# Decoder block on eight cores: the feed-forward stage's second tile gets half of its taps from TensorE, its first tile is quantised during the second tile's attention, and all engine orders are laid anew

## The chip, the cores and the metric

The program runs on all 8 NeuronCores of one Trainium2 chip, one batch element on each core; the cores exchange nothing. The time of a run is the device time in microseconds of the slowest core. TensorE multiplies matrices (in the trace PE, and PEld for its weight loads), VectorE (DVE), ScalarE (ACT) and GpSimd (POOL) work elementwise, SyncE (SP) issues the transfers. Each engine runs its own list of instructions in order; engines wait for one another with semaphores.

## The reference, cut to what matters

A core computes, for 256 tokens of width 256: two Mamba layers (a selective scan over 512 channels with 16 states each), cross-attention with 16 heads over 256 context tokens, and a feed-forward stage; a layer norm follows each. The feed-forward stage is the part whose arithmetic the change moves:

```python
def act_quant(x):                      # per token
    scale = 127.0 / clip(max(abs(x), axis=-1), 1e-05)
    return clip(round(x * scale), -128, 127) / scale
h = bit_linear(x, w1)                  # 256 -> 1024 hidden channels, ternary weights
h = depthwise_conv1d(h.T, conv_w, conv_b).T   # 3 taps along the tokens, padding 1
h = silu(h)
return bit_linear(h, w2)               # 1024 -> 256, h quantised per token by act_quant
```

The three taps of a token need its neighbours; its scale needs the largest of its 1024 values.

## The kernel before, in words

The 256 tokens are two tiles of 128 (t = 0 and 1). The Mamba layers run as four visits v = 2*layer + tile; a visit has 16 units s (two states of two blocks of 128 channels). For each unit ScalarE makes decays (`unit_decay`), TensorE or GpSimd the inputs (`unit_input`), VectorE scans (`scan`, L1180), GpSimd multiplies with the C rows (`weigh`, L1518, a ring of three buffers) and TensorE adds up in PSUM (`add_unit`, L725). `gate` (L1189) ends a visit. After visit 2 tile 0 is complete, and its attention is interleaved with visit 3; after `gate 3` come the rest of tile 0's attention, tile 1's attention and the feed-forward stage.

Attention goes by 8 pairs of heads u: `scores` (L810, L813), `maximum` (L1283, DVE), `exps` (L1060, ACT), `turn_probs` (L822, eight 128x128 transposes for two pairs), `copy_probs` (L1069, ACT), `weigh_values` (L833, 4 matrix products with only 17 moving columns, 8 records in the trace). `normalise_o` (L1290, L1293) waits for all eight `weigh_values`; then `turn_o`, `copy_oT`, `project_o` (L850) and `add_o` (L1300) follow one another.

The feed-forward stage of tile t: `norm_2`, `quantise`, `turn_tokens` (L856, L860), `copy_tokens` (L1081, L1083), `linear_1` in two halves of four channel blocks (L871), `unscale` of each half into the tile `hidden` (L1341), `middle_tap` with bias on ScalarE (L1091), `outer_taps` on VectorE (L1353, L1357), each for c = 0 to 3 with two channel blocks, `silu_hidden` (L1101), and `largest` (L1366, L1370), the largest value over the channels on each partition. After both tiles `turn_largest` (L879), `scale_hidden`, `scale_rows` (L885), `quantise_hidden` of c = 0 to 3 over all 256 tokens (L1387, L1390), `linear_2` (L893) and, with sum and norm, `add_ffn` (L1396) to the end. A tile's last token needs the next tile's first, so `settled(0)` is tokens 0 to 126 and `settled(1)` 127 to 255.

What an engine does when is laid down by one list, ORDER, of 728 parts with their arguments; each engine goes through it and runs the parts that are its own. Its rows give no time; a part waits for its semaphores.

## Time and profile before

| what | us |
|---|---|
| runs of before: median (lowest to highest of 3) | 249.13 (247.24 to 249.47) |
| the profiled execution's own time | 249.07 |
| its slowest core (core 7): span | 247.4 |
| its other cores: span | 241.9 to 244.0 |
| busy on core 7: PE, DVE, ACT, POOL | 191.1, 169.8, 157.9, 146.6 |

The span is from a core's first to its last instruction; the run's time is the slowest core's span and 1.7 us around it. All times below count from the start of a core's span. On core 7 the Mamba visits fill the time to about 178, tile 1's attention goes from 183 to 216 and what follows to 247.4 is the feed-forward stage.

### The profile page before, as it was taken

The page shows a single profiled execution, that of the slowest core. Times are in us where ns is not written, and L with a number is a line of the kernel's source. Part 1 is how long each engine was busy: PE and PEld are TensorE (multiplying, and loading weights), DVE is VectorE, ACT ScalarE, POOL GpSimd, SP SyncE. Part 2 cuts the span into 40 slices and gives each one's busy share as a digit, 9 for nine tenths or more (in the row PEclk, how much of TensorE's full clock was granted, in tenths as well). Part 3 has the DMA queues.
Part 4 walks back from the last instruction along what each step waited for, and adds up shares of the span by engine and source line. Part 5 has one row for each costly group of instructions (what it writes and reads, how often), then busy time and mean ns, then how long its engine had stood idle before and what let it go on. Part 6 is the DMA issues. An engine that isn't in the chain of part 4 may idle for free.

```text
span 247.4 us, 3555 instructions; the slowest of 8 cores (241.9 to 247.4 us)
## 1 busy us (share of the span) xinstructions
PE 191.1 (77%) x1146; PEld 155.0 (63%) x1146; DVE 169.8 (69%) x261; ACT 157.9 (64%) x429; POOL 146.6 (59%) x168
## 2 busy tenths in 40 slices
PE   0688499698798998789996887698999999731170
PEld 0575388486577977678874775566878789521030
DVE  2036999968987639889369498866552472689865
ACT  2357598996698789986976685259434773357100
POOL 5700269989999989999979889768712000000001
...
DMA packets 7142, 16.32 MB, mean 66 GB/s; under 512 B 690, under 2 KB 4658, under 8 KB 6484
## 3 DMA queue, kind: packets, MB, share of 16 engines
...
## 4 chain that ended last, share of the span: by engine, by line
PE 43%; POOL 15%; DVE 15%; ACT 14%; issue 8%; DMA 1%; POOLq 0%; SPq 0%; DVEq 0%; ACTq 0%
POOL weighted L1518 10%; PE y_ps L833 6%; PE u_ps L707 5%; PE y_ps L725 5%; ACT decay L1016 3%; PE bank L636 3%; POOL u_sb L1496 3%; ACT d_ps L1016 3%; PE bank L622 2%; PE bank L822 2%; DVE state L1180 2%; PE bank L810 2%; PE u_ps L893 2%; DVE state L1366 2%; PE y_ps L652 1%
## 5 line engine op out<-in xcount | busy, mean ns | idle before, releaser
L1518 POOL TENSOR_TENSOR weighted<-state,c_rows 128x512 f32<-128x512 f32 x64 | 82.6, 1312 | 11.3 <-PE y_ps L725 7.4
L1496 POOL TENSOR_TENSOR u_sb<-dtx,b_rows 128x512 f32<-128x512 f32 x32 | 43.3, 1365 | 20.0 <-DMA b_rows<-bc_rows_dram 17.2
L1180 DVE TENSOR_TENSOR_SCAN state<-decay,u_ps 128x512 f32<-128x512 f32 x32 | 38.5, 1203 | 15.2 <-PE u_ps L714 7.1
L1180 DVE TENSOR_TENSOR_SCAN state<-d_ps,u_sb 128x512 f32<-128x512 f32 x32 | 38.6, 1205 | 6.1 <-issue 3.6
L707 PE MATMUL u_ps<-b_diag,dtxT 128*128 128x256 f32 x128 | 40.2, 452 | 2.9 <-ACT dtxT L996 2.1
L725 PE MATMUL y_ps<-ident,weighted 128*128 128x128 f32 x256 | 38.9, 291 | 3.8 <-POOL weighted L1518 3.6
L1016 ACT ACTIVATE decay<-dt,negA 128x127 f32<-128x127 f32 x128 | 40.5, 389 | 1.0 <-DVE state L1180 0.6
L1532 POOL TENSOR_TENSOR ln_rstd<-ln_var,minus_half 128x1 f32<-128x1 f32 x8 | 4.7, 583 | 61.3 <-DVE ln_var L1237 61.3
L1016 ACT ACTIVATE d_ps<-dt,negA 128x127 f32<-128x127 f32 x128 | 39.3, 355 | 1.1 <-DVE state L1180 1.1
L725 PEld LDWEIGHTS y_ps<-ident,weighted 128*128 128x128 f32 x256 | 31.7, 153 | 9.1 <-POOL weighted L1518 6.3
L707 PEld LDWEIGHTS u_ps<-b_diag,dtxT 128*128 128x128 f32 x128 | 26.6, 225 | 8.2 <-ACT dtxT L996 3.0
L833 PEld LDWEIGHTS y_ps<-va,pT 128*128 128x128 f32 x128 | 17.3, 213 | 0.4
L833 PE MATMUL y_ps<-va,pT 128*128 128x17 f32 x128 | 17.1, 275 | 0.0
L636 PE MATMUL bank<-conv_in,conv_diag 128*128 128x128 f32 x128 | 15.0, 275 | 0.5 <-ACT conv_in L938 0.5
L636 PEld LDWEIGHTS bank<-conv_in,conv_diag 128*128 128x128 f32 x128 | 14.6, 192 | 0.9 <-issue 0.9
L1060 ACT ACTIVATE c_rows<-bank,negmax 128x256 f32<-128x256 f32 x20 | 8.1, 479 | 8.6 <-DVE negmax L1283 8.6
L1091 ACT ACTIVATE state<-state,taps 128x127 f32<-128x127 f32 (+1 forms) x16 | 6.6, 481 | 9.1 <-DVE state L1341 9.1
L1283 DVE TENSOR_REDUCE negmax<-bank 128x2 f32<-128x512 f32 x10 | 6.5, 685 | 6.4 <-PE bank L813 6.4
L622 PE MATMUL bank<-hT,w_in 128*128 128x128 f32 x64 | 9.4, 310 | 1.5 <-ACT hT L931 1.5
L622 PEld LDWEIGHTS bank<-hT,w_in 128*128 128x128 f32 x64 | 9.0, 223 | 2.3 <-ACT hT L931 1.9
L1200 DVE TENSOR_REDUCE abs_sum<-state 128x1 f32<-128x2048 f32 x2 | 4.6, 2282 | 7.7 <-DMA state<-in_ffn_w 7.7
L683 PE MATMUL bank<-ident,dtx 128*128 128x128 f32 x16 | 3.1, 324 | 6.9 <-DVE dtx L1161 6.9
...
## 6 DMA issues: line engine op xcount, KB each, us to landing
...
```

Of the source, the lines that this page charges most:

```text
L622: mm = pe.matmul(half_bank(half)[:, e % 2 * W:(e % 2 + 1) * W], w_in[layer(v)][:, k * E + e * P:k * E + (e + 1) * P], hT[:, k, :], start=( ...
L636: mm = pe.matmul(half_bank(half)[:, e % 2 * W:(e % 2 + 1) * W], conv_diag[:, e * CONV + c, :], conv_in[layer(v)][:, e, tile(v) * W + c:til ...
L707: mm = pe.matmul(u_ps[g % 2][:, e * 2 * W:(e + 1) * 2 * W], dtxT[v % 2][:, (chunk(s) + e) * P:(chunk(s) + e + 1) * P], b_diag[v % 2][:, 2 ...
L725: mm = pe.matmul(y_ps[v % 2][:, (chunk(s) + e) * P:(chunk(s) + e + 1) * P], weighted[g % RING][:, e, n, :], ident[:, :], start=False, stop ...
L833: mm = pe.matmul(y_ps[t][:, head * (DK + 1):(head + 1) * (DK + 1)], pT[i % AHEAD][:, h, k, :], va[:, k, head, :], start=(k == 0), stop=(k ...
L1016: a = nc.scalar.activation((decay if on_pe(s) else d_ps)[g // 2 % DECAYS][:, e, n, 1:], dt[v % 2][:, chunk(s) + e, 1:], ACT.Exp, scale=neg ...
L1060: a = nc.scalar.activation(probs[i % AHEAD][:, h, :], pair_bank(t, u)[:, h * L:(h + 1) * L], ACT.Exp, bias=negmax[i % AHEAD][:, h:h + 1])
L1091: nc.scalar.activation(y[:, e, at], hidden[:, e, at.start + 1:at.stop + 1], ACT.Identity, bias=taps[:, e, TAPS:TAPS + 1], scale=taps[:, e, ...
L1180: nc.vector.tensor_tensor_scan(state[:, slot(s), :, :].rearrange("p c l -> p (c l)"), (decay if on_pe(s) else d_ps)[g // 2 % DECAYS][:, :, ...
L1283: nc.vector.tensor_reduce(negmax[i % AHEAD][:, :], pair_bank(t, u)[:, :].rearrange("p (h l) -> p h l", h=2), AX.X, ALU.max, negate=True).t ...
L1496: nc.gpsimd.tensor_tensor(u_sb[g % 2][:, :, :, :], dtx[v % 2][:, chunk(s):chunk(s) + 2, :].unsqueeze(2).to_broadcast([P, 2, 2, W]), b_rows ...
L1518: nc.gpsimd.tensor_tensor(weighted[g % RING][:, :, :, :], state[:, slot(s), :, :].rearrange("p (e n) l -> p e n l", e=2), c_rows[v % 2][:, ...
```

## The change

Four things change.

1. In tile 1, `unscale`d blocks 0 to 3 are no longer filtered by `middle_tap` and `outer_taps`. A new part `tap(c)` on TensorE multiplies them with diagonal matrices of the three taps (12 f32 matrix products of 129 columns in all, into `d_bank`), and `silu_tapped(c)` on ScalarE applies bias and silu straight from PSUM. Blocks 4 to 7 keep their path. The diagonals (768 KB) are loaded into `conv_diag` after visit 3's convolution.
2. Tile 1's second `linear_1` half writes into the other tile's PSUM bank, so it need not wait until the first half is `unscale`d.
3. Tokens 0 to 126 get their scale on their own (`turn_largest 0`, `scale_first`, `scale_rows 0`) and are quantised by `quantise_hidden 0 0` and `0 1` ahead of tile 1's `unscale`. At the end only tokens 127 to 255 are quantised. `linear_2` has two parts of 8 products per tile pair in place of four of 4.
4. ORDER is a new list throughout, from the first visit on.

The core of the diff (the list ORDER left out):

```diff
+    ffn_diag = conv_diag[:, 0:KH // 2 * TAPS, :]
...
+    def h_bank(t, half):
+        return y_ps[0] if t == 0 else y_ps[1 - half]
...
+                if v == VISITS - 1:
+
+                    sp.wait_ge(conv_ready, 2 * VISITS)
+                    sp.dma_start(ffn_diag, d["ffn_diag"]).then_inc(tap_diag_loaded, 16)
...
-                after(pe, hidden_ready, 2 * t + half)
+                after(pe, hidden_ready, 2 * t if t else half)
+                if t and half:
+                    pe.wait_ge(scaled_ready, 2)
...
+            def tap(c):
+
+                pe.wait_ge(tap_diag_loaded, 32)
+                pe.wait_ge(pT_copied, PAIRS * TILES)
+                pe.wait_ge(hidden_ready, 2 * TILES - 1)
+                at = settled(TILES - 1)
+                n = at.stop - at.start
+                for e in (2 * c, 2 * c + 1):
+                    for k in range(TAPS):
+                        mm = pe.matmul(d_bank[c][:, e % 2 * n:(e % 2 + 1) * n], ffn_diag[:, e * TAPS + k, :],
+                                       hidden[:, e, at.start + k:at.stop + k], start=(k == 0), stop=(k == TAPS - 1))
+                mm.then_inc(tapped, 1)
...
-                pe.wait_ge(yq_ready, c + 1)
+                pe.wait_ge(yq_ready, TILES + c + 1)
                 for t in range(TILES):
-                    for e in (2 * c, 2 * c + 1):
+                    for e in range(c * KH // 2, (c + 1) * KH // 2):
...
+            def silu_tapped(c):
+
+                act.wait_ge(tapped, c + 1)
+                at = settled(TILES - 1)
+                n = at.stop - at.start
+                for e in (2 * c, 2 * c + 1):
+                    a = nc.scalar.activation(y[:, e, at], d_bank[c][:, e % 2 * n:(e % 2 + 1) * n], ACT.Silu,
+                                             bias=taps[:, e, TAPS:TAPS + 1])
+                if c:
+                    a.then_inc(silu_ready, 1)
...
+            def scale_first():
+
+                rows_of = slice(0, P - 1)
+                ve.wait_ge(amaxT_ready, 1)
+                nc.vector.tensor_reduce(amax[rows_of, 1, 0:1], y_ps[0][rows_of, 0:P], AX.X, ALU.max).then_inc(amax2_ready, 1)
+                ve.wait_ge(amax2_ready, 1)
+                nc.vector.tensor_scalar(amax[rows_of, 1, 0:1], amax[rows_of, 1, 0:1], TINY, 1.0 / LEVELS, ALU.max,
+                                        ALU.mult).then_inc(token_step[1], 1)
+                ve.wait_ge(token_step[1], 1)
+                nc.vector.reciprocal(scale[rows_of, 1, 0:1], amax[rows_of, 1, 0:1]).then_inc(scale2_ready, 1)
+                ve.wait_ge(scale2_ready, 1)
+                nc.vector.tensor_scalar(diag2[rows_of, 0, rows_of], ident[rows_of, rows_of], scale[rows_of, 1, 0:1], None,
+                                        ALU.mult).then_inc(diag2_ready, 1)
```

Where the list moves instructions, three places matter for what follows. Line numbers after the change are higher by 10 on TensorE and by 44 on VectorE.

TensorE in tile 1's attention, before, from the second group of scores' `project_o 0` (L850) on. L822 are `turn_probs`, L833 `weigh_values`, L856 and L860 `turn_tokens 0`, L871 `linear_1`, L841 `turn_o 1`:

```order
L850 MATMUL y_ps<-wq_wo,xc 128x256 x2
L822 MATMUL bank<-ident,c_rows 128x128 x4
L833 MATMUL y_ps<-va,pT 128x17 x8
L822 MATMUL u_ps<-ident,c_rows 128x128 x8
L822 MATMUL d_ps<-ident,c_rows 128x128 x8
L833 MATMUL y_ps<-va,pT 128x17 x8
L856 MATMUL y_ps<-sp_exp,ones 128x128
L860 MATMUL y_ps<-ident_b,zs 128x128 x2
L833 MATMUL y_ps<-va,pT 128x17 x8
L871 MATMUL y_ps<-sp_ln,ffn_wq 128x128 x8
L833 MATMUL y_ps<-va,pT 128x17 x4
L841 MATMUL y_ps<-ident,xc 128x128 x2
```

The same stretch after the change:

```order
L860 MATMUL y_ps<-wq_wo,xc 128x256 x2
L832 MATMUL bank<-ident,c_rows 128x128 x8
L832 MATMUL u_ps<-ident,c_rows 128x128 x8
L843 MATMUL y_ps<-va,pT 128x17 x12
L866 MATMUL y_ps<-sp_exp,ones 128x128
L870 MATMUL y_ps<-ident_b,zs 128x128 x2
L883 MATMUL y_ps<-sp_ln,ffn_wq 128x128 x8
L843 MATMUL y_ps<-va,pT 128x17 x4
L832 MATMUL d_ps<-ident,c_rows 128x128 x8
L883 MATMUL y_ps<-sp_ln,ffn_wq 128x128 x8
L843 MATMUL y_ps<-va,pT 128x17 x12
L851 MATMUL y_ps<-ident,xc 128x128 x2
```

The last two pairs' transposes (`d_ps`) stood ahead of `turn_tokens 0`, and now stand behind it and behind the first half of `linear_1`; both halves of `linear_1` now stand ahead of the last three `weigh_values`.

VectorE from tile 0's `quantise` (its last row is the first here) to `add_o 1`, after the change. Before, both maxima (L1327 here) stood ahead of `add_o 0`, and two of the four tap pairs (L1397, L1401) and the second `unscale` (L1385) behind `add_o 1` (L1344):

```order
L1374 TENSOR_SCALAR zs<-dt 128x256
L1327 TENSOR_REDUCE negmax<-d_ps 128x2 x2
L1381 MEMSET state 128x8
L1382 MEMSET state 128x8
L1385 TENSOR_TENSOR state<-y_ps,sp_exp 128x4x128
L1397 SCALAR_TENSOR_TENSOR state<-state,taps 128x127 x2
...
L1385 TENSOR_TENSOR state<-y_ps,sp_exp 128x4x128
L1334 RECIPROCAL recip<-y_ps 128x16
L1337 TENSOR_TENSOR xc<-y_ps,recip 128x256
L1397 SCALAR_TENSOR_TENSOR state<-state,taps 128x127 x2
...
L1344 TENSOR_TENSOR b_rows<-y_ps,b_rows 128x256
```

The maxima of the last two pairs now come after tile 0's whole norm and quantisation.

VectorE behind `add_o 1`, after the change: `largest 0` (L1410, L1414), `norm_2 1` (L1285), `scale_first` (L1420 to L1427), then `quantise 1`, of which the first row is shown:

```order
L1410 TENSOR_REDUCE state<-state 128x127 x2
L1414 TENSOR_TENSOR state<-state 128x127
L1285 TENSOR_SCALAR b_rows<-b_rows,ln_mean,ln_rstd 128x256
L1420 TENSOR_REDUCE amax<-y_ps 127x1
L1422 TENSOR_SCALAR amax<-amax 127x1
L1425 RECIPROCAL scale<-amax 127x1
L1427 TENSOR_SCALAR state<-ident,scale 127x127
L1364 TENSOR_REDUCE amax<-b_rows 128x1
```

Before, `norm_2 1` and `quantise 1` stood directly behind the second `unscale`, and `largest 0` between tile 1's two `unscale`s.

## Rows read from the trace of the kernel before

**Rows 1.** Two cores: span and mean granted TensorE clock.

```profile
core 0: 242.3 us, clock 0.867
core 7: 247.4 us, clock 0.849
```

**Rows 2.** Timeline of core 7's DVE, gates 2 and 3: start, length, instruction.

```profile
140.97 0.69 DVE L1189 TENSOR_TENSOR gated<-y_ps,zs 128x512 f32<-128x512 f32 x1 [0.53 <-PE y_ps L725]
...
177.61 0.69 DVE L1189 TENSOR_TENSOR gated<-y_ps,zs 128x512 f32<-128x512 f32 x1 [0.17 <-PE y_ps L725]
```

**Rows 3.** The same two gates on core 0.

```profile
139.63 0.69 DVE L1189 TENSOR_TENSOR gated<-y_ps,zs 128x512 f32<-128x512 f32 x1 [0.53 <-PE y_ps L725]
...
172.60 0.69 DVE L1189 TENSOR_TENSOR gated<-y_ps,zs 128x512 f32<-128x512 f32 x1 [0.44 <-PE y_ps L725]
```

**Rows 4.** Core 7, one stretch: busy time (instructions) of PE, PEld, DVE, ACT, POOL, granted clock.

```profile
154.00:170.00 16.00, 13.05 (x56) 9.13 (x56) 10.71 (x12) 7.70 (x23) 12.29 (x14) 0.68 0.00 0
```

**Rows 5.** The same view of core 7, from tile 1's attention on.

```profile
187.00:190.00 3.00, 3.00 (x16) 3.00 (x16) 0.01 (x1) 1.58 (x3) 0.73 (x1) 0.53 0.00 0
190.00:206.60 16.60, 16.13 (x132) 13.25 (x130) 8.71 (x24) 11.10 (x28) 0.55 (x1) 1.00 0.00 1
206.60:212.00 5.40, 4.89 (x30) 4.78 (x29) 1.06 (x3) 1.54 (x6) 0.00 (x0) 0.53 0.01 3
212.00:240.00 28.00, 10.82 (x49) 6.60 (x50) 23.27 (x66) 9.87 (x22) 0.55 (x1) 0.50 0.00 0
```

**Rows 6.** Timeline of core 7's POOL, visit 2's boundary.

```profile
91.37 7.61 POOL L1518 TENSOR_TENSOR weighted<-state,c_rows 128x512 f32<-128x512 f32 x6 [1.01 <-PE y_ps L725]
```

**Rows 7.** Timeline of core 7, tile 1's attention.

```profile
187.39 1.92 PE L822 MATMUL bank<-ident,c_rows 128*128 128x128 f32 x8
...
199.24 1.03 PE L850 MATMUL y_ps<-wq_wo,xc 128*128 128x256 f32 x4
...
201.09 1.59 ACT L1060 ACTIVATE c_rows<-d_ps,negmax 128x256 f32<-128x256 f32 x4
201.26 0.41 DVE L1300 TENSOR_TENSOR b_rows<-y_ps,b_rows 128x256 f32<-128x256 f32 x1
...
205.08 0.28 DVE L1330 TENSOR_SCALAR zs<-dt 128x256 bf16<-128x256 f32 x1
...
206.15 2.86 PE L833 MATMUL y_ps<-va,pT 128*128 128x17 f32 x16
...
209.66 1.83 PE L833 MATMUL y_ps<-va,pT 128*128 128x17 f32 x8
...
211.53 0.26 DVE L1290 RECIPROCAL recip<-y_ps 128x16 f32<-128x16 f32 x1 [0.86 <-PE y_ps L833]
```

**Rows 8.** Timeline of core 7, from `add_o 1` to `add_ffn 0`.

```profile
215.83 0.42 DVE L1300 TENSOR_TENSOR b_rows<-y_ps,b_rows 128x256 f32<-128x256 f32 x1 [1.43 <-PE y_ps L850]
...
219.66 0.29 DVE L1330 TENSOR_SCALAR zs<-dt 128x256 bf16<-128x256 f32 x1
...
222.61 0.69 DVE L1341 TENSOR_TENSOR state<-y_ps,sp_exp 128x512 f32<-128x512 f32 x1 [0.58 <-PE y_ps L871]
...
223.37 2.00 DVE L1366 TENSOR_REDUCE state<-state 128x127 f32<-128x508 f32 x2
...
226.38 1.65 ACT L1091 ACTIVATE state<-state,taps 128x129 f32<-128x129 f32 x4 [0.99 <-DVE state L1341]
...
227.26 0.61 DVE L1353 SCALAR_TENSOR_TENSOR state<-state,taps 128x129 f32<-128x129 f32 x2
...
230.43 1.97 DVE L1366 TENSOR_REDUCE state<-state 128x129 f32<-128x516 f32 x2
...
236.23 0.69 DVE L1387 TENSOR_TENSOR state<-state,bank 128x512 f32<-128x512 f32 x1 [1.31 <-PE bank L885]
...
237.44 3.96 PE L893 MATMUL u_ps<-ffn_wq,state 128*128 128x256 bf16 x16 [1.24 <-DVE state L1390]
...
241.44 0.48 DVE L1396 SCALAR_TENSOR_TENSOR dt<-u_ps,factor,b_rows 128x256 f32<-128x256 f32 x1 [0.89 <-PE u_ps L893]
```

**Rows 9.** The page's groups: out<-in, count | busy, mean ns of one | idle before.

```profile
L636 PE MATMUL bank<-conv_in,conv_diag 128*128 128x128 f32 x128 | 15.0, 275 | 0.5 <-ACT conv_in L938 0.5
```

334 lines of the change are left out of this document (174 added, 160 removed).

## The prediction

> **What bounds the kernel now.** I read first the spans of all cores, then the chain that ended last, then the timeline from the third gate on, and the granted clock by stretch. The run's time is core 7's span and 1.7 us. Core 7 took 5.1 us more than core 0 [rows 1], and most of it, 3.7 us, between gates 2 and 3: 36.6 us against 33.0 [rows 2, 3]. In that stretch its TensorE was granted a mean clock of 0.68 [rows 4]. The kernel's time thus holds a share that comes from when the clock falls, and on which core.
>
> To gate 3 GpSimd is the engine that is nearly always busy; it waits here and there for a free ring buffer, 1.01 us at 91.37 [rows 6]. Behind gate 3 the bound changes hands. Tile 1's attention, 190 to 212, is TensorE's: busy 16.1 of 16.6 us at full clock, then 4.9 of 5.4 at half clock [rows 5]. The fall comes at about 206.6, while TensorE is busy; what it does there are `weigh_values` with 17 columns: 16 records take 2.86 us across the fall, the next 8 take 1.83 [rows 7]. From 212 on VectorE is busy 23.3 of 28 us, with TensorE at 0.50 throughout [rows 5]. The feed-forward stage of tile 1 is therefore VectorE's, and its start hangs on the last `weigh_values`.
>
> **The change part by part.** I place everything on core 7's clock of before, and first leave the time to gate 3 as it is.
>
> Mamba visits. The new list moves `project_z 2` in front of the `add_unit` that GpSimd waits for, but lets two of these follow at once, ahead of the projection of rows. The 1.01 us wait [rows 6] should go. Other moves in the visits exchange neighbours, and GpSimd's work stays the same. I take -1.0. The order cannot show new waits, so the bounds are -4 (three more such waits gone) and +2 (two new ones).
>
> Gate 3 to `add_o 1`. The second score group moves forward, since tile 0's last `weigh_values` are done before tile 1's scores: I put `project_o 0` at 198.3 in place of 199.24 [rows 7]. `add_o 0` to the end of `quantise 0` took 4.1 us (201.26 to 205.36 [rows 7]); now it starts at 199.5, for nothing but the maxima 4 and 5 is ahead of it, and ends at 203.6. Only then come the maxima 6 and 7, 1.3 us, and behind `copy_tokens` the last two pairs' `exps`, 1.6 us [rows 7], from 205.4 to 207.0. Before, these `exps` were done at 202.7. TensorE does the values of pairs 1 to 3, `turn_tokens`, the first `linear_1` and the value product of pair 4 in the meantime, to 207.2. What is left for it is: eight transposes, the second `linear_1`, three `weigh_values`. If the clock falls at about the same time as before (it does the same kind of work there, with more small gaps), these are at half clock: 1.92 (187.39 [rows 7]), 1.0, and 3 x 1.83 = 5.5 [rows 7], so `normalise_o 1` starts at 215.7 in place of 211.53 [rows 7]. The chain from there to `add_o 1` took 4.3 us (to 215.83 [rows 8]) at half clock already; two tap pairs on VectorE, 2.1 us (two rows of 0.61 each for a pair, 227.26 [rows 8]), fit beside it. So `add_o 1` is **4.2 us later**. Bounds: 5.1 if the clock falls 2 us sooner; 1.2 us earlier than before if it never falls, with transposes and values at half the price.
>
> `add_o 1` to `add_ffn 0`, before 25.6 us (215.83 to 241.44 [rows 8]). Before, `quantise 1` ended 4.1 us after `add_o 1` began, an `unscale` of 0.7 in a wait inside. Now `largest 0` stands there, 2.0 and 0.25 for the fold [rows 8], then `scale_first`: a PE pass and four small VectorE operations. The detour for both tiles, from the end of `largest 1` (232.7) to 236.23, took 3.5 us with two PE passes and five operations [rows 8]; half of it hides behind `norm_2`, so 1.2, between 0.7 and 1.8. `quantise 1` ends at +6.85 (4.1 - 0.7 + 2.25 + 1.2). To the first `unscale` 2.65 as before (219.95 to 222.61 [rows 8]): +9.5. `quantise_hidden 0 0` and `0 1`, four operations in 2.1 us, lie under that wait and cost nothing; without that cover they would cost 2.1. First `unscale` done +10.2, the second +11.1, 0.65 later than the 226.28 of before.
>
> Then TensorE's taps. 12 f32 products are 24 records. At full clock such records took 15.0/128 = 0.117 us [rows 9], at half clock twice that: 2.8 or 5.6 us. The trace has half clock throughout this stage [rows 5], so they end at +15.8. `silu_tapped 1` adds two operations of 0.41 (1.65/4 [rows 8]): +16.7. VectorE's own two tap pairs end at about +14.1 and ScalarE's middle taps at +12.8, so TensorE is last, and VectorE stands idle for over 2 us: the 2.1 us of tap work that it lost are not gained. `largest 1` to the scaled quantisation 5.8 (230.43 to 236.23 [rows 8]): +22.5. Quantising half the tokens leaves `linear_2` as the last piece: its first part can start after 1.2, and 16 products that took 3.96 with small waits [rows 8] need at least 3.4 without them: 4.6 to 5.2, I take 4.7 (before 5.2). Sum +27.2 against 25.6, **1.6 us more**. The end behind it, 6 us, is unchanged. The diagonals' transfer follows visit 3's row loads in SyncE's queue and has over 80 us.
>
> The sum is -1.0 + 4.2 + 1.6 = +4.8, on the profiled execution's 249.07, which is 0.06 below the median of the runs: **253.8 us**.
>
> **The rivals.**
>
> *The clock stays up (faster).* TensorE is never idle for long between 187 and 212, and yet fell twice, at 187 and at 206.6 [rows 5]. Both falls follow stretches of mostly 17-column products. The new list breaks these: eight of them run before tile 1's scores, and full-width products stand between the rest. If that keeps the clock, `add_o 1` comes 1.2 us early, and if it also stays up for the tail, taps cost 2.8 and hide behind VectorE's, which ends the taps at +14.6; two PE passes are 0.6 shorter and the last products take 1.5 less: `add_ffn` at +23.0, 2.6 less than before. Sum -1.0 - 1.2 - 2.6 = -4.8: 244.3. With the clock up in the attention alone it is -1.0 - 1.2 + 1.6: 248.5. It decides whether the clock holds beyond 207. Against it: the values are as many as before, and 1.0 to 3 us of waiting stand in between. The Trainium skill (TensorE: Matmul & The Clock Gate, Part 1) puts the half-rate state behind idle time of the array, and by that rule alone the attention would keep full clock and the time would be this rival's; the falls at 187 and 206.6 came in busy stretches, so this trace does not bear that rule out, and I leave the rival small.
>
> *No core falls behind before gate 3.* Core 7's 3.7 us more than core 0 are of a kind that the new list may lose, as `turn_q 0` to `scores 0 0` stand elsewhere. Then 253.8 - 3.6 = 250.2. For it: seven of eight cores had no such loss. Against it: other runs of before are as slow as this one.
>
> *The list gains more in the visits.* GpSimd's waits for VectorE and TensorE between 50 and 178 are the only thing that can go; with the whole bound of -4 the time is 250.8. New waits in the same places would give 256.8.
>
> *The taps warm the clock themselves.* Dense work brought the clock back within 3 us at 190 [rows 5]. If it does so in the taps, 1.5 us are saved: 252.3, inside the forecast.
>
> **How the numbers follow.** The forecast, 251.6 to 256.5, gets 0.45. No core behind, or more gained in the visits (249 to 251.6): 0.17. Clock up in the attention only (247 to 249.5): 0.13. Clock up to the end (243 to 246.6): 0.12, and 0.05 for other gains of that size. New waits or an earlier fall (256.5 to 259): 0.08. A measurement of this kernel tells about 1% from no change, 2.5 us. Slower by more (over 251.6): 0.53. Within: 0.30. Faster (under 246.6): 0.17. The range 245.0 to 257.5 leaves out the outer parts of the first and last cases.
>
> **What would show it.** `normalise_o 1` about 4 us later from gate 3 than the 33.9 of before, with the last three `weigh_values` at 1.83 each; the last two `exps` behind `copy_tokens`; VectorE idle for some 2 us before `largest 1`, released by ScalarE's silu of the second tap bank; taps of 24 records in 5 to 6 us; `add_ffn 0` about 27 us behind `add_o 1`. It would be wrong if the clock row showed 1.00 beyond gate 3 + 30, or if gate 3 itself moved by more than 2 us.

## The result and the profile after

The changed kernel takes **254.99 us** in the median of four runs (254.0 to 255.28), the kernel before beside it 248.19 (246.67 to 249.47). The ratio is 1.033, with a 95% interval of 1.027 to 1.040. The profiled execution took 254.8 us, with core 7 the slowest.

Spans and clock of two cores after the change, as in [rows 1]:

```profile
core 1: 248.5 us, clock 0.874
...
core 7: 253.1 us, clock 0.855
```

Gates 2 and 3 on core 7 (VectorE's timeline: start, length), as in [rows 2]:

```profile
140.68 0.69 DVE L1233 TENSOR_TENSOR gated<-y_ps,zs 128x512 f32<-128x512 f32 x1 [0.70 <-PE y_ps L735]
...
175.54 0.69 DVE L1233 TENSOR_TENSOR gated<-y_ps,zs 128x512 f32<-128x512 f32 x1 [0.81 <-PE y_ps L735]
```

The same on core 0, as in [rows 3]:

```profile
139.45 0.69 DVE L1233 TENSOR_TENSOR gated<-y_ps,zs 128x512 f32<-128x512 f32 x1 [0.64 <-PE y_ps L735]
...
174.30 0.69 DVE L1233 TENSOR_TENSOR gated<-y_ps,zs 128x512 f32<-128x512 f32 x1 [0.80 <-PE y_ps L735]
```

Core 7's gate 3 came 2.1 us earlier than before [rows 2], core 0's 1.7 us later [rows 3]: no core fell behind between gates 2 and 3 in this profile, and the others come later. The stretch of [rows 4] now reads clock 0.84 in place of 0.68:

```profile
154.00:170.00 16.00, 15.26 (x90) 12.37 (x91) 12.94 (x15) 11.85 (x37) 12.04 (x15) 0.84 0.00 0
```

GpSimd's wait of [rows 6] at 91 has gone; the next one is half as long:

```profile
90.38 5.13 POOL L1579 TENSOR_TENSOR weighted<-state,c_rows 128x512 f32<-128x512 f32 x4
96.07 3.74 POOL L1579 TENSOR_TENSOR weighted<-state,c_rows 128x512 f32<-128x512 f32 x3 [0.55 <-PE y_ps L735]
```

From gate 3 on the cores of one kernel run almost alike, so I now count from each core's own gate 3 and write G+. VectorE's last instruction ends at G+67.3 to G+67.6 on the eight cores of before and at G+74.4 to G+75.4 after. The loss therefore lies behind gate 3. Core 7 after, busy time and clock by stretch, as in [rows 5] (the clock is the third number from the right):

```profile
177.00:183.00 6.00, 6.00 (x40) 4.50 (x38) 3.10 (x8) 2.37 (x6) 1.43 (x2) 1.00 0.00 0
183.00:196.60 13.60, 13.52 (x59) 10.55 (x59) 4.82 (x13) 4.15 (x11) 1.27 (x2) 0.50 0.00 1
196.60:206.90 10.30, 9.54 (x75) 7.78 (x73) 5.65 (x17) 6.89 (x18) 0.55 (x1) 0.99 0.00 0
206.90:222.00 15.10, 13.05 (x62) 11.64 (x62) 6.76 (x24) 8.89 (x19) 0.00 (x0) 0.50 0.01 2
222.00:232.00 10.00, 4.21 (x23) 3.09 (x23) 8.65 (x24) 0.56 (x3) 0.55 (x1) 0.50 0.00 0
232.00:238.00 6.00, 3.99 (x25) 3.79 (x24) 4.14 (x11) 3.43 (x9) 0.00 (x0) 0.81 0.00 0
238.00:253.00 15.00, 5.25 (x20) 2.89 (x20) 7.64 (x21) 0.00 (x0) 1.19 (x2) 0.60 0.05 17
```

The second row is what my sum does not have. For 13.6 us TensorE is busy almost without a break (13.52) and is granted half its clock. In the 6 us ahead of the fall it was busy throughout, at full clock (first row). Before, the spell at this place lasted 3.4 us on all eight cores (G+8.8 to G+12.2 on core 7). Now it lasts 13.7 us on three cores, core 7 among them (G+7.5 to G+21.2), and 10.2 us on the other five (G+10.1 to G+20.3 on four of them). TensorE's timeline on core 7 in it, and then in the second spell:

```profile
181.12 3.35 PE L843 MATMUL y_ps<-va,pT 128*128 128x17 f32 x24
184.31 1.95 PE L832 MATMUL bank<-ident,c_rows 128*128 128x128 f32 x8
186.05 0.64 PE L793 MATMUL u_ps<-ident,b_diag 128*128 128x128 f32 x2
186.47 1.73 PE L843 MATMUL y_ps<-va,pT 128*128 128x17 f32 x8
188.04 2.05 PE L802 MATMUL u_ps<-zs,wq_wo 128*128 128x128 f32 x8
189.89 1.73 PE L843 MATMUL y_ps<-va,pT 128*128 128x17 f32 x8
191.55 1.22 PE L820 MATMUL d_ps<-kx,dtxT 32*128 32x512 f32 x2
...
207.19 1.01 PE L883 MATMUL y_ps<-sp_ln,ffn_wq 128*128 128x128 bf16 x8 [0.73 <-ACT sp_exp L1116]
207.99 1.83 PE L843 MATMUL y_ps<-va,pT 128*128 128x17 f32 x8
209.66 1.95 PE L832 MATMUL d_ps<-ident,c_rows 128*128 128x128 f32 x8
211.40 1.06 PE L883 MATMUL y_ps<-sp_ln,ffn_wq 128*128 128x128 bf16 x8
212.25 5.25 PE L843 MATMUL y_ps<-va,pT 128*128 128x17 f32 x24
```

`project_q` (L802) takes 2.05 us and each `weigh_values` (L843) 1.73: all at the price of half clock. The lower part is the one that the prediction drew: a value product, eight transposes at 1.95, the second `linear_1`, and three value products in 5.25. VectorE and ScalarE around it (late maxima, late `exps` behind `copy_tokens`, `normalise_o 1`, `add_o 1`):

```profile
205.83 1.28 DVE L1327 TENSOR_REDUCE negmax<-d_ps 128x2 f32<-128x512 f32 x2
...
206.93 1.57 ACT L1093 ACTIVATE c_rows<-d_ps,negmax 128x256 f32<-128x256 f32 x4
...
217.54 0.26 DVE L1334 RECIPROCAL recip<-y_ps 128x16 f32<-128x16 f32 x1 [4.28 <-PE y_ps L843]
...
221.85 0.42 DVE L1344 TENSOR_TENSOR b_rows<-y_ps,b_rows 128x256 f32<-128x256 f32 x1 [1.43 <-PE y_ps L860]
```

The rows that answer to [rows 8], VectorE behind `add_o 1` (L1410 `largest`, L1420 `scale_first`, L1385 `unscale`, L1457 `add_ffn`) with TensorE's taps (L896) and `linear_2` (L926):

```profile
223.06 1.95 DVE L1410 TENSOR_REDUCE state<-state 128x127 f32<-128x508 f32 x2
...
226.00 0.29 DVE L1420 TENSOR_REDUCE amax<-y_ps 127x1 f32<-127x128 f32 x1 [0.35 <-PE y_ps L905]
...
231.29 0.69 DVE L1385 TENSOR_TENSOR state<-y_ps,sp_exp 128x512 f32<-128x512 f32 x1 [0.56 <-PE y_ps L883]
...
232.13 3.95 PE L896 MATMUL d_ps<-state,conv_diag 128*128 128x129 f32 x24
...
236.78 1.97 DVE L1410 TENSOR_REDUCE state<-state 128x129 f32<-128x516 f32 x2 [0.99 <-ACT state L1142]
...
243.54 3.59 PE L926 MATMUL u_ps<-ffn_wq,state 128*128 128x256 bf16 x16 [1.25 <-DVE state L1452]
...
247.18 0.48 DVE L1457 SCALAR_TENSOR_TENSOR dt<-u_ps,factor,b_rows 128x256 f32<-128x256 f32 x1 [2.62 <-PE u_ps L926]
```

`add_ffn 0` comes 25.3 us behind `add_o 1`, before 25.6 [rows 8]. So core 7's 5.7 us in the span are made up of -2.1 (gate 3), +8.1 (gate 3 to `add_o 1`: 46.3 against 38.2) and -0.3. The ratios of the next section leave out executions that are over 1.5% above their kernel's fastest or have one die over 1% behind the other; of the kernel with the values behind the scores these are seven of ten, at 257.3 to 258.1 us.

### The profile page after: what moved, and what is told of

The parts are those of the page before. It is cut to its first block, busy times and chain, and to the rows that moved or that the text cites. A ratio compares the mean times of both kernels' runs of the same rounds, so it can differ in the third digit from the quotient of the medians.

```text
span 253.1 us, 3605 instructions; the slowest of 8 cores (248.5 to 253.1 us)
## 1 busy us (share of the span) xinstructions
PE 199.4 (79%) x1173; PEld 162.0 (64%) x1173; DVE 167.5 (66%) x257; ACT 156.5 (62%) x428; POOL 146.5 (58%) x168
## 4 chain that ended last, share of the span: by engine, by line
PE 40%; ACT 19%; POOL 15%; DVE 12%; issue 11%; DMA 1%; POOLq 0%; ACTq 0%; SPq 0%; DVEq 0%
POOL weighted L1579 10%; PE y_ps L843 7%; ACT decay L1049 4%; PE u_ps L717 4%; ACT d_ps L1049 4%; POOL u_sb L1557 3%; PE bank L646 3%; PE y_ps L735 2%; PE y_ps L662 2%; PE d_ps L896 2%; DVE state L1410 2%; PE bank L632 1%; DMA x<-in_x 1%; PE y_ps L883 1%; DVE state L1224 1%
## 5 line engine op out<-in xcount | busy, mean ns | idle before, releaser
L1557 POOL TENSOR_TENSOR u_sb<-dtx,b_rows 128x512 f32<-128x512 f32 x32 | 42.9, 1355 | 21.2 <-DMA b_rows<-bc_rows_dram 18.6
L1593 POOL TENSOR_TENSOR ln_rstd<-ln_var,minus_half 128x1 f32<-128x1 f32 x8 | 4.9, 608 | 69.9 <-DVE ln_var L1281 69.9
L735 PE MATMUL y_ps<-ident,weighted 128*128 128x128 f32 x256 | 36.7, 281 | 8.2 <-POOL weighted L1579 8.2
L1049 ACT ACTIVATE d_ps<-dt,negA 128x127 f32<-128x127 f32 x128 | 39.3, 355 | 3.5 <-DVE state L1224 3.5
L735 PEld LDWEIGHTS y_ps<-ident,weighted 128*128 128x128 f32 x256 | 29.4, 145 | 14.2 <-POOL weighted L1579 11.8
L717 PE MATMUL u_ps<-b_diag,dtxT 128*128 128x256 f32 x128 | 37.0, 420 | 1.4 <-ACT dtxT L1029 1.4
L717 PEld LDWEIGHTS u_ps<-b_diag,dtxT 128*128 128x128 f32 x128 | 24.7, 212 | 4.9 <-ACT dtxT L1029 1.9
L843 PEld LDWEIGHTS y_ps<-va,pT 128*128 128x128 f32 x128 | 20.9, 251 | 0.8 <-ACT pT L1102 0.6
L843 PE MATMUL y_ps<-va,pT 128*128 128x17 f32 x128 | 20.6, 304 | 0.3 <-ACT pT L1102 0.3
L1093 ACT ACTIVATE c_rows<-bank,negmax 128x256 f32<-128x256 f32 x20 | 7.8, 478 | 7.5 <-DVE negmax L1327 7.5
L1327 DVE TENSOR_REDUCE negmax<-bank 128x2 f32<-128x512 f32 x10 | 6.4, 683 | 5.4 <-PE bank L823 5.4
L623 PE MATMUL bank<-ident,xn 128*128 128x128 f32 x8 | 2.1, 357 | 8.5 <-ACT xn L1023 8.4
L662 PE MATMUL y_ps<-w_mix,hT 128*128 128x512 f32 x16 | 8.8, 676 | 0.0
```

The source lines that it names most:

```text
L662: mm = pe.matmul(y_ps[v % 2][:, :], hT[:, k, :], w_mix[layer(v)][:, W_Z + k * E:W_Z + (k + 1) * E], start=(k == 0), stop=(k == KD - 1))
L717: mm = pe.matmul(u_ps[g % 2][:, e * 2 * W:(e + 1) * 2 * W], dtxT[v % 2][:, (chunk(s) + e) * P:(chunk(s) + e + 1) * P], b_diag[v % 2][:, 2 ...
L735: mm = pe.matmul(y_ps[v % 2][:, (chunk(s) + e) * P:(chunk(s) + e + 1) * P], weighted[g % RING][:, e, n, :], ident[:, :], start=False, stop ...
L843: mm = pe.matmul(y_ps[t][:, head * (DK + 1):(head + 1) * (DK + 1)], pT[i % AHEAD][:, h, k, :], va[:, k, head, :], start=(k == 0), stop=(k ...
L1049: a = nc.scalar.activation((decay if on_pe(s) else d_ps)[g // 2 % DECAYS][:, e, n, 1:], dt[v % 2][:, chunk(s) + e, 1:], ACT.Exp, scale=neg ...
L1093: a = nc.scalar.activation(probs[i % AHEAD][:, h, :], pair_bank(t, u)[:, h * L:(h + 1) * L], ACT.Exp, bias=negmax[i % AHEAD][:, h:h + 1])
```

## The experiments

Each kernel ran on the eight cores, the kernel before beside it on the same chip. The table has the ratio to before, and three points of each kernel's profile on its eight cores: `normalise_o 1`, `add_o 1` and the end of VectorE's last instruction, counted from gate 3. In the kernel before, the eight cores end within 0.3 us of one another, so that half a microsecond between such kernels can be read off them, while the time of the slowest core scatters by 1%. Where the clock parts the cores of a kernel, their ends lie up to 3.5 us apart (in one case more), and the table gives the range.

| kernel | ratio to before, 95% interval | normalise_o 1, G+ | add_o 1, G+ | end, G+ |
|---|---|---|---|---|
| before | 1 | 33.4 to 34.0 | 37.7 to 38.3 | 67.3 to 67.6 |
| changed | 1.033 (1.027 to 1.040) | 41.0 to 42.0 | 45.3 to 46.3 | 74.4 to 75.4 |
| changed, last pairs back | 1.021 (1.014 to 1.028) | 39.2 to 41.5 | 43.5 to 45.8 | 73.6 to 74.9 |
| changed, values behind scores | 1.005 (0.998 to 1.012) | 36.8 to 37.6, one 39.3 | 41.1 to 41.9, one 43.6 | 70.9 to 71.8, one 73.8 |
| changed, both back | 1.019 (1.008 to 1.029) | 39.2 to 40.1, one 44.8 | 43.5 to 44.4, one 49.1 | 73.8 to 74.7, one 78.0 |
| changed, visits of before | 1.022 (1.013 to 1.032) | 38.6 to 42.3 | 42.9 to 46.6 | 72.9 to 76.3 |
| changed, attention of before | 1.013 (1.010 to 1.017) | 36.3 to 37.0 | 40.7 to 41.4 | 70.5 to 71.3 |
| changed, no tensor taps | 1.033 (1.030 to 1.036) | 41.1 to 42.0 | 45.4 to 46.3 | 75.0 to 75.9 |
| before, tensor taps | 1.000 (0.995 to 1.004) | 33.1 to 34.0 | 37.3 to 38.3 | 66.5 to 66.9 |
| before, values ahead | 1.016 (1.010 to 1.023) | 36.4 to 39.7 | 40.7 to 44.1 | 70.4 to 73.7 |
| new visits, rest of before, tensor taps | 1.000 (0.995 to 1.004) | 34.1 to 34.4 | 38.4 to 38.7 | 67.6 to 67.8 |
| before, dense work doubled | 1.005 (1.000 to 1.010) | 32.7 to 32.9 | 37.0 to 37.2 | 66.6 to 66.8 |
| before, narrow work doubled | 1.015 (1.008 to 1.023) | 35.9 to 37.4 | 40.2 to 41.7 | 69.9 to 71.0 |
| the combination, linear_1 behind turn_o | 1.015 (1.008 to 1.021) | 33.3 to 33.7 | 40.7 to 41.2 | 69.0 to 70.5 |

My theory after the result was that two things had gone wrong in the attention: value products ahead of tile 1's first scores that prolong the first half-clock spell, and the late `exps` of the last two pairs. The first four kernels take these apart.

**The last two pairs back.**

```diff
-("turn_probs", 1, 2), ("exps", 1, 5), ("add_o", 0), ("turn_probs", 1, 3),
+("maximum", 1, 6), ("turn_probs", 1, 2), ("exps", 1, 5), ("maximum", 1, 7), ("add_o", 0), ("turn_probs", 1, 3),
...
+("exps", 1, 6), ("exps", 1, 7),
...
+("turn_probs", 1, 6), ("norm_2", 0), ("turn_probs", 1, 7),
...
-("turn_tokens", 0), ("maximum", 1, 6), ("copy_tokens", 0), ("maximum", 1, 7), ("exps", 1, 6), ("linear_1", 0, 0),
+("turn_tokens", 0), ("copy_tokens", 0), ("linear_1", 0, 0),
```

> The changed kernel with one move in the list: the maxima, exps, transposes and copies of tile 1's last two pairs stand where they stood before, ahead of tile 0's norm and quantisation; everything else is the new list. Theory A (the late exps cost the attention its 4 us by themselves): normalise_o 1 starts about 4 us earlier from gate 3 than the G+42.0 of the changed kernel, and the run takes about 251. Theory B (the clock's fall at G+7.8 and its long stay at half speed cost all of it, and the late exps hide behind that): normalise_o 1 moves by under 1 us and the run takes 254 to 255.

`normalise_o 1` moved by 0.5 us on most cores, as theory B has it. On one core it moved by 2.0, and there the clock's second fall came 3 us later. The late `exps` by themselves cost half a microsecond at most.

**Tile 0's last values behind tile 1's first scores.**

```diff
-("weigh_values", 0, 6), ("copy_xqT", 1), ("project_q", 1), ("weigh_values", 0, 7), ("copy_q", 1), ("scores", 1, 0), ("normalise_o", 0),
+("copy_xqT", 1), ("project_q", 1), ("copy_q", 1), ("scores", 1, 0), ("maximum", 1, 0), ("weigh_values", 0, 6),
+("maximum", 1, 1), ("exps", 1, 0), ("weigh_values", 0, 7),
...
+("turn_probs", 1, 1), ("normalise_o", 0), ("copy_probs", 1, 0), ("turn_o", 0), ("weigh_values", 1, 0),
```

> The changed kernel with the other move taken back: tile 0's last two weigh_values, normalise_o 0 and turn_o 0 stand behind tile 1's first scores as before, instead of ahead of them. Theory A (narrow products ahead of the scores keep the clock down from G+8 to G+21): the clock is back at 1.00 by G+13, first maximum at about G+15 instead of G+18.7, add_o 0 at about G+23.5 instead of G+26.3, the run 251 to 252. Theory B (the length of the half-clock spell is set by something else, such as the state in which the visits leave the clock): the spell stays at 12 us or more and the run at 254 to 255.

The first spell shrank by 3.4 us, to 6.8 on six cores and 10.2 on two; the clock came back at G+16.8 to 17.8, where theory A had G+13. The first maximum came at G+16.2 to 17.1 instead of G+17.7 to 18.8, `add_o 0` at G+24.3 to 25.1 instead of 25.4 to 26.3, and the end 3.7 us earlier on seven cores. Only 1.2 of the 3.7 us were won by `add_o 0`. The ratio to before is 1.005 instead of 1.033, but it rests on three of ten executions. In the other seven one or two cores had spans of 254.4 to 256.4 us, at a mean clock of 0.844 to 0.850, so that this kernel as a whole is not shown to be faster than the changed one. On those seven cores of the profile the clock also came back for a while in the values at the end; on the eighth it did not. Core 0 of this kernel, from G+34 on:

```profile
207.50:210.80 3.30, 2.64 (x24) 2.54 (x23) 1.21 (x3) 1.64 (x4) 0.00 (x0) 1.00 0.00 0
```

The same stretch on core 1:

```profile
207.50:210.80 3.30, 3.30 (x20) 3.30 (x17) 0.95 (x2) 1.95 (x5) 0.00 (x0) 0.50 0.00 0
```

That return is worth 2.5 us at `normalise_o 1` (36.8 against 39.3), with the same instructions in the same order. It is the larger part of the 3.7: the core without it ends at G+73.8, 0.8 us ahead of most cores of the changed kernel.

**Both moves back.** The two edits above together.

> The changed kernel with both moves taken back (the last two pairs ahead of tile 0's norm, and tile 0's last values behind tile 1's scores). If the two costs are separate and add: normalise_o 1 at about G+34 as before, and the run at 247 to 248, about 7 us under the changed kernel. If they overlap: 249 to 251.

The costs do not add. With the last pairs back too, seven cores did not see the clock return near G+34, and have `normalise_o 1` at G+39.2 or later, exactly where the one unlucky core of the kernel above stood. So at equal clock the place of the last pairs made no difference here (39.24 against 39.26 us). The eighth core is a case of its own: its first spell lasted 20.5 us, with TensorE busy for 19.27 of 20.40 us in it, and it ended at G+78.0.

```profile
185.60:206.00 20.40, 19.27 (x74) 13.29 (x75) 5.90 (x12) 6.94 (x18) 0.72 (x1) 0.50 0.00 1
```

This core's span, 255.8 us at a mean clock of 0.849, is like those of the late cores of the kernel above. That these had the same long spell is likely but not shown: there is no trace of them.

What still separates this kernel's other cores from G+33.9 is 1.5 us that are lost at `add_o 0` already (G+25.15 against G+23.65), and how many products stand behind the second fall: four value products and two `linear_1` halves, where before had two value products and one half.

**The visits of before.** The list of before up to gate 3, the changed kernel's from there.

At the seam:

```diff
-("exps", 0, 4), ("add_bias", 0), ("add_unit", 3, 15), ("exps", 0, 5), ("weigh_values", 0, 2), ("gate", 3), ("turn_gated", 3),
+("add_unit", 3, 15), ("weigh_values", 0, 1), ("add_bias", 0), ("gate", 3), ("exps", 0, 5), ("weigh_values", 0, 2),
+("turn_gated", 3),
```

> The list of before up to gate 3, and the changed kernel's list and code from gate 3 on. If the new visits are worth the 1.0 us that was forecast, the run takes about 256. If they are a loss on the median core, whose gate 3 came 1 us later in the changed kernel, the gates of cores 0 to 6 come at about 173 and the run takes 253 to 254.5. The stretch behind gate 3 should repeat the changed kernel's: half clock from about G+8 to G+21, normalise_o 1 at G+42; if instead the state of the visits sets this spell, it is 3 to 5 us long as before.

The long spell came again, with the first maximum at G+18.8 to 19.2. The visits do not set it. Over six profiles with the old visits (48 cores) gate 3 comes at 173.3 in the median, over seven with the new ones (56 cores) at 174.3; the latest core of a profile lies between 174.3 and 179.2 with the old and between 174.8 and 177.1 with the new ones. The new visits cost the middle core 1 us; the ratios, 1.022 and 1.033, have overlapping intervals and don't tell the two apart.

**The attention of before in the changed kernel.**

The list of before from gate 3 to `outer_taps 0 1`, but with `linear_1 0 1` ahead of `weigh_values 1 7`. The end of the stretch:

```diff
-("linear_1", 0, 1), ("weigh_values", 1, 5), ("copy_probs", 1, 6), ("copy_probs", 1, 7), ("outer_taps", 0, 1),
-("weigh_values", 1, 6), ("weigh_values", 1, 7), ("unscale", 0, 1), ("normalise_o", 1),
+("turn_tokens", 0), ("weigh_values", 1, 5), ("copy_tokens", 0), ("weigh_values", 1, 6), ("linear_1", 0, 0),
...
+("linear_1", 0, 1), ("weigh_values", 1, 7), ("outer_taps", 0, 1), ("unscale", 0, 1), ("normalise_o", 1),
```

> The changed kernel with the order of before from gate 3 to the first linear_1 (tile 0's last values behind tile 1's scores, turn_q ahead of the last transposes, values 3 to 6 around turn_tokens); only the second linear_1 half stays ahead of the last weigh_values, since the new tail needs tile 0's taps early. Theory A (what counts is how much narrow and dense work stands ahead of the clock's two falls and behind them, so that the order alone makes the 8 us): the first half-clock spell shrinks to 3 to 5 us, normalise_o 1 comes at G+34 to G+35.5, the last VectorE instruction ends at G+67.5 to G+69, and the run takes 246.5 to 249. Theory B (the new visits leave a state behind gate 3 that the order cannot repair): the spell stays at 8 us or more, the end at G+71 or later, and the run at 250 or more.

The spell shrank to 3.4 us on six cores and 6.8 on two, and the end came 4 us earlier than in the changed kernel (G+70.5 to 71.3), but 2 us later than I expected. The values behind the scores alone had left a spell of 6.8 to 10.2 us; up to the scores, TensorE's order differs from that kernel's in `turn_q 1` and `add_bias 1`, which stand ahead of tile 0's last transposes here. The value products are thus one part of the long spell; the place of `turn_q 1` may be another, but no run moved it alone. For the 2 us, the reason is the one piece I had left in its new place, the second `linear_1` of tile 0. TensorE on core 1:

```profile
205.41 1.01 PE L880 MATMUL y_ps<-sp_ln,ffn_wq 128*128 128x128 bf16 x8
207.37 1.01 PE L880 MATMUL y_ps<-sp_ln,ffn_wq 128*128 128x128 bf16 x8 [0.94 <-DVE state L1382]
```

It waits 0.94 us for VectorE's `unscale`, since both halves use one PSUM bank, and runs 1.0 itself, with the last value product queued behind it.

**Taps alone, on both kernels.** First the kernel before with TensorE's taps and nothing else, then the changed kernel without them.

```diff
-("middle_tap", 1, 0), ("largest", 0, 1), ("middle_tap", 1, 1), ("unscale", 1, 1), ("outer_taps", 1, 0), ("middle_tap", 1, 2),
-("middle_tap", 1, 3), ("outer_taps", 1, 1), ("outer_taps", 1, 2), ("silu_hidden", 1), ("outer_taps", 1, 3),
+("largest", 0, 1), ("unscale", 1, 1), ("tap", 0), ("middle_tap", 1, 2), ("outer_taps", 1, 2), ("middle_tap", 1, 3),
+("tap", 1), ("silu_tapped", 0), ("outer_taps", 1, 3), ("silu_tapped", 1), ("silu_hidden", 1),
```

> The kernel before, its list unchanged but for tile 1's blocks 0 to 3, whose taps run on TensorE with silu from PSUM (no early quantisation, no other move). VectorE loses 2.1 us of tap work between unscale and largest. If TensorE's taps take 5.6 us at half clock as forecast, they end after VectorE's own taps and the run is within 0.5 us of before; if they take under 4 us, as the changed kernel showed, VectorE becomes the bound and up to 1.5 us are won. A run slower than before by over 1 us would say that the taps themselves are a loss.

```diff
-("unscale", 1, 1), ("tap", 0), ("middle_tap", 1, 2), ("outer_taps", 1, 2), ("middle_tap", 1, 3), ("tap", 1),
-("silu_tapped", 0), ("outer_taps", 1, 3), ("silu_tapped", 1), ("silu_hidden", 1),
+("middle_tap", 1, 0), ("middle_tap", 1, 1), ("unscale", 1, 1), ("outer_taps", 1, 0), ("middle_tap", 1, 2),
+("middle_tap", 1, 3), ("outer_taps", 1, 1), ("outer_taps", 1, 2), ("silu_hidden", 1), ("outer_taps", 1, 3),
```

> The changed kernel with the taps of tile 1's blocks 0 to 3 back on ScalarE and VectorE, in the order of before; early quantisation and the rest of the new list stay. From the first unscale of tile 1 to largest 1 before took 7.8 us and the changed kernel 5.5 us: if the taps on TensorE make that difference, this run is 2.3 us slower than the changed kernel behind add_o 1 (last VectorE instruction about 31.4 us behind add_o 1 instead of 29.1). If the difference was only cover for other work, it is 0.5 us or less.

From `add_o 1` to the end: before 29.4 us, with taps 28.5 to 28.9 on six cores; changed 29.1, without taps 29.6. (Two more cores reach `add_o 1` up to 0.9 us sooner and end with the others.) The taps on TensorE are worth 0.5 to 0.9 us, and the early quantisation with its order takes back 0.1 to 0.6. My expectation for the second of the pair, 2.3 us, fell. There VectorE starts `largest 1` at 15.1 us behind `add_o 1` with no wait ahead of it, where in the changed kernel it starts at 14.9 after waiting 0.99:

```profile
234.33 0.61 DVE L1399 SCALAR_TENSOR_TENSOR state<-state,taps 128x129 f32<-128x129 f32 x2
234.85 1.97 DVE L1408 TENSOR_REDUCE state<-state 128x129 f32<-128x516 f32 x2
```

VectorE's saved 2.1 us of tap work turn into waits for ScalarE and TensorE: 0.72 us ahead of its own first tap and 0.99 ahead of `largest 1`, on core 7.

**The other way round: before with the values ahead.**

```diff
-("copy_probs", 0, 6), ("project_q", 1), ("copy_probs", 0, 7), ("copy_q", 1), ("scores", 1, 0), ("maximum", 1, 0),
-("weigh_values", 0, 6), ("maximum", 1, 1), ("exps", 1, 0), ("weigh_values", 0, 7), ("maximum", 1, 2),
+("copy_probs", 0, 6), ("weigh_values", 0, 6), ("project_q", 1), ("weigh_values", 0, 7), ("copy_probs", 0, 7),
+("copy_q", 1), ("scores", 1, 0), ("maximum", 1, 0), ("maximum", 1, 1), ("exps", 1, 0), ("maximum", 1, 2),
```

> The kernel before with one move: tile 0's last two weigh_values stand ahead of tile 1's first scores (one on each side of project_q), as in the changed kernel. Theory A (narrow products there hold the clock down): the half-clock spell behind gate 3 grows from 3 to 5 us to 8 us or more, the first maximum comes 2 us or more later than its G+14.9, and the run is 2 to 5 us slower than before. Theory B (only TensorE's own time moves, with nothing lost): the first maximum comes 1.7 us later for the two products, and this is given back since the values are out of the way behind the scores: the run within 0.5 us of before.

One move costs the kernel before 3 to 6 us at the end. The spell lasted 10.2 us on two cores, 13.7 on three and 20.5 on three. On core 0, one of the last, TensorE was busy for 19.5 of 20 us in it:

```profile
182.00:202.00 20.00, 19.50 (x83) 14.26 (x83) 3.71 (x8) 7.53 (x18) 0.73 (x1) 0.50 0.00 1
```

The first maximum came at G+19.0 to 19.7, 4 to 5 us later than before, for two products of 0.9 us each at full clock.

**Dense work doubled, narrow work doubled.** Is it the delay, or the kind of work? Two kernels add work to TensorE in nearly the same place: eight 128x128 transposes, or sixteen records of value products.

In `turn_probs`:

```diff
+                if t == 0 and u >= 6:
+                    for h in range(2):
+                        for k in range(TILES):
+                            mm = pe.transpose(pair_bank(t, u)[:, (h * TILES + k) * P:(h * TILES + k + 1) * P],
+                                              probs[i % AHEAD][:, h, k * P:(k + 1) * P], ident[:, :])
                 mm.then_inc(pT_ready, 1)
```

> The kernel before, with the transposes of tile 0's pairs 6 and 7 (128x128, 8 records) issued twice in their place; the second round writes the same values. It asks whether any added TensorE time behind gate 3 prolongs the half-clock spell or only narrow products do. Theory A (dense work ends the spell, narrow work holds it): 1.0 to 1.9 us more TensorE time, the clock back at 1.00 at the same time as before or sooner (by G+13), the first maximum at most 1.5 us later than G+14.9, the end at most 1.5 us later than G+67.6. Rival (any added time or delay there does what the moved values did): a spell of 8 us or more and the end at G+70 or later.

In `weigh_values`:

```diff
+                if t == 0 and u in (4, 5):
+                    for h in range(2):
+                        head = 2 * u + h
+                        for k in range(TILES):
+                            mm = pe.matmul(y_ps[t][:, head * (DK + 1):(head + 1) * (DK + 1)], pT[i % AHEAD][:, h, k, :],
+                                           va[:, k, head, :], start=(k == 0), stop=(k == TILES - 1))
                 mm.then_inc(pv_done, 1)
```

> The kernel before, with tile 0's weigh_values of pairs 4 and 5 (17 moving columns, 16 records) issued twice in their place, just ahead of where the other run doubles the transposes; the second round writes the same values. Theory A (narrow products bring the clock down and hold it): the fall comes earlier than G+9, the spell grows to 6 us or more, and the end comes 2.5 us or more later than G+67.6, more than the 1.9 us that 16 such records take at full clock. Rival (their time alone counts): the spell keeps its 3 to 5 us and the end moves by 1.9 us or less.

The dense work made the stage behind gate 3 **shorter**: the end at G+66.6 to 66.8 on all eight cores, 0.9 us before the kernel that does not do it. The narrow work made it 2.3 to 3.4 us longer. Core 0 of the dense kernel (G is 173.16): first fall, then clock up to 205.9:

```profile
182.00:185.70 3.70, 3.70 (x21) 3.70 (x21) 0.57 (x2) 1.50 (x4) 0.72 (x1) 0.55 0.00 0
185.70:205.90 20.20, 19.62 (x166) 16.64 (x163) 9.47 (x26) 12.04 (x30) 0.55 (x1) 1.00 0.01 2
```

Core 0 of the kernel before (G is 172.60), the same two stretches:

```profile
181.70:184.90 3.20, 3.20 (x17) 3.20 (x18) 0.32 (x1) 1.79 (x4) 0.73 (x1) 0.51 0.00 0
184.90:202.00 17.10, 16.63 (x135) 13.75 (x134) 8.71 (x24) 11.43 (x29) 0.55 (x1) 1.00 0.01 1
```

The first spell is as long (3.4 us on all eight cores of both), the scores start 0.9 us later, but the second fall comes at G+32.6 instead of G+29.3, and by then all of tile 1's values are done (`normalise_o 1` at G+32.7). Core 0 with the narrow work doubled (G is 172.61):

```profile
180.00:190.50 10.50, 10.03 (x55) 9.73 (x58) 1.87 (x7) 2.90 (x7) 1.27 (x2) 0.56 0.00 0
```

Its spell lasts 10.2 us, as on one more core; on the other six it lasts 6.8. For the first spell the kind of work thus matters, with one reserve: the narrow records were twice as many as the dense ones, took about twice the time and stood a little earlier.

For the second fall the kind of work is not shown to matter. With the narrow work doubled it came later too, at G+32.6 to G+35.9. And on core 2 of the kernel before with TensorE's taps, where nothing was added, the first spell lasted 6.8 us, the first maximum came at G+16.3, the second fall at G+32.5, and `normalise_o 1` at G+33.6, 0.3 us earlier than in the kernel before. Its two stretches (G is 173.28):

```profile
181.95:188.65 6.70, 6.23 (x31) 5.14 (x31) 0.73 (x2) 2.66 (x6) 0.73 (x1) 0.50 0.01 2
188.80:205.70 16.90, 16.90 (x146) 14.71 (x142) 8.78 (x25) 11.01 (x27) 0.55 (x1) 1.00 0.00 0
```

A mere delay of the scores by 0.9 to 1.3 us is therefore a rival to the dense work as the cause of the later fall, and no run here decides between them. The ratio of the dense kernel, 1.005, does not show the stage's gain: a run's time is that of the core that is latest at gate 3, and this scatters by more.

**A combination**, and the same with one more move.

The first takes the changed list up to gate 3 and the list and code of before with TensorE's taps behind it. At the seam, against the changed list:

```diff
-("weigh_values", 0, 3), ("maximum", 0, 6), ("offset_x", 1),
+("maximum", 0, 6), ("weigh_values", 0, 3), ("norm_f_add", 1),
...
-("turn_probs", 0, 6), ("root_1", 1), ("turn_probs", 0, 7), ("copy_probs", 0, 6), ("norm_1", 1), ("copy_probs", 0, 7), ("turn_q", 1),
+("turn_q", 1), ("add_bias", 1), ("turn_probs", 0, 6), ("copy_xqT", 1), ("turn_probs", 0, 7), ("copy_probs", 0, 6), ("project_q", 1),
```

> A combination: the changed kernel's list up to gate 3, and from there the list of before with tile 1's first four blocks tapped on TensorE (as in the kernel before with tensor taps), without early quantisation. If the two parts that did not hurt can be added, the end comes at G+66.8, the slowest core's gate 3 at 175 to 176.5 instead of 177.6, and the run takes 244 to 247, 0 to 1.5% under before. If the new visits leave their mark behind gate 3 (the clock falls at another point), the end comes at G+68 or later and the run is at or above before.

```diff
-("weigh_values", 1, 6), ("linear_1", 0, 0), ("weigh_values", 1, 7), ("normalise_o", 1),
+("weigh_values", 1, 6), ("weigh_values", 1, 7), ("normalise_o", 1), ("unscale", 0, 0),
...
-("turn_o", 1), ("linear_1", 0, 1), ("copy_oT", 1), ("project_o", 1),
+("turn_o", 1), ("linear_1", 0, 0), ("copy_oT", 1), ("project_o", 1), ("linear_1", 0, 1),
```

> The combination with one more move, from the finding that each product behind the clock's second fall costs double: tile 0's first linear_1 half stands behind turn_o 1 instead of ahead of tile 1's last weigh_values, the second half behind project_o 1. Theory A: normalise_o 1 comes 1.0 us earlier (G+32.9), but VectorE's first unscale and taps of tile 0 move out of its idle time ahead of normalise_o 1, so at most 0.5 us is left at the end. Rival: VectorE, which is the bound behind add_o 1, loses the full 1.2 to 2.4 us of taps and the end comes at G+68 or later.

The combination ties with before (1.000, interval 0.995 to 1.004). It ends at G+67.6 to 67.8, 0.8 us later than the old visits with the same rest: the first maximum comes at G+15.8 instead of G+14.9. The last kernel shows how not to save. `normalise_o 1` came 0.8 us earlier and `add_o 1` 2.4 us later. ScalarE and TensorE on core 0 (L1108 `middle_tap`, L1093 `copy_oT`, L854 `project_o`):

```profile
210.09 1.64 ACT L1108 ACTIVATE state<-state,taps 128x127 f32<-128x127 f32 x4 [6.73 <-DVE state L1369]
211.63 0.36 ACT L1093 ACTIVATE xc<-y_ps 128x256 f32<-128x256 f32 x1
...
212.14 2.04 PE L854 MATMUL y_ps<-wq_wo,xc 128*128 128x256 f32 x4 [2.95 <-ACT xc L1093]
```

`copy_oT 1` stood in ScalarE's queue behind the middle taps, which now wait for the later `linear_1`, and `project_o` waited 2.95 us for it. Neither theory had named that queue. None of the twelve kernels is measurably faster than before.

## Why the prediction was right, and where it was not

The sum said +4.8 on the profiled execution, and it was 254.8 us, +5.7; the direction held. Its three terms did not: they missed by -1.1, +3.9 and -1.9 us, and that the sum came out within 1 us is luck. Both of the signs that I had named for being wrong also appeared, narrowly: core 7's gate 3 moved by 2.07 us where I allowed 2, and its clock stayed up to G+31.4, beyond G+30.

**Mamba visits, -1.0.** Core 7 gained 2.1 us. The median over the cores lost 1.2 (173.2 to 174.4). The run's time goes by the slowest core and got the former. The wait at 91 went as said. The term was too small for the core that set the time and of the wrong sign for the others. Its size there is chance too: a core that takes 36.2 us from gate 2 to gate 3, as core 7 took 36.6 before, is found in four of the seven other profiles with the new visits. The rival that no core falls behind came true to a part, and was hidden by the rest.

**Gate 3 to `add_o 1`, +4.2: this is the step that failed; it measured +8.1.** It can be cut in three. From `normalise_o 1` to `add_o 1` I said 4.3 and it was 4.3. From `add_o 0` to `normalise_o 1` I said 16.2 (199.5 to 215.7) and it was 15.7. The miss is all ahead of `add_o 0`. I had it come 1.8 us earlier than before, at G+21.9 in place of G+23.65, because the value products no longer stood between the scores; it came at G+26.3. "The values of pairs 6 and 7 are done before tile 1's scores" was costed as a gain, at full clock, on the assumption that the clock does there what it did before. It did not: on core 7 it fell at G+7.5 and came back at G+21.2, and the products between went at double price. I had seen both falls in the old trace, at 187 and at 206.6 [rows 5], and priced only the second. Moving the products back brought `add_o 0` 1.2 us nearer and, with the clock's return behind it, the end 3.7 us; moving them ahead in the kernel before cost 3 to 6. The whole order of before up to there shortened the spell to 3.4 us on six cores and had `add_o 0` at G+24.5, so the two products are a part of the miss, not all of it.

One reason that I gave for the +4.2, the late `exps`, was also off: at equal clock they cost 0 to 0.5 us. The other, the products that stand behind the second fall, is what counts, and its 16.2 us were nearly right. From the changed kernel's G+41.2 (the value on most cores) the path back to before is: order of the attention as before 4.3 us (to 36.9), second `linear_1` behind the values 2.6 (to 34.35), visits 0.45 (to 33.9), 7.3 together.

**`add_o 1` to `add_ffn 0`, +1.6: it measured -0.3.** The first `unscale` at +9.5 was measured at +9.44, so `largest 0`, `scale_first` and the hidden `quantise_hidden 0` were costed rightly. From `largest 1` to the scaled quantisation I said 5.8 and it was 5.55; then 4.7 and it was 4.85. The taps are the miss: 3.95 us in place of 5.6. The rival that they warm the clock themselves is what happened (0.81 in that stretch): `largest 1` starts at +14.9 in place of +16.7, and VectorE's wait ahead of `largest 1` was 0.99 instead of 2.

**The rivals.** "The clock stays up" fell at both places. The Trainium skill (TensorE: Matmul & The Clock Gate, Part 1) ties the half rate to idle time of the array. The runs here disagree in one direction: TensorE was busy for 13.5 of 13.6 us and for 19.5 of 20 us at 0.50, and for 6.00 of 6.00 us ahead of the first of these falls. Idle time of TensorE, as the profile counts it, did not bring the clock down at G+7.5 on core 7 and did not keep it down in these two stretches.

Three things stay open. Why the clock returned at G+34 on seven cores of one kernel and not on the eighth is not settled, but the traces hold a lead that I had not followed: how early after gate 3 a core's first fall comes. On the eighth core it came at G+10.02, on the five others with a spell as long at G+10.05 to 10.15. In the kernel before with the values ahead the spell lasted 20.5 us on the cores with the fall at G+8.61 to 8.63, 13.7 at G+8.71 to 8.91, and 10.2 at G+9.55 and 9.70; with the narrow work doubled, 10.2 at G+8.59 and 8.61, and 6.8 from G+8.73 on. A tenth of a microsecond parts the cases. What makes the late cores at 255 us, in seven of ten executions of one kernel, is open too. And whether the dense trick on top of TensorE's taps beats the kernel before was not tried; the stage would end 0.9 and 0.5 to 0.9 us sooner if both hold, which the scatter at gate 3 may still hide.
